# A GRU over 2048 sequences with vocabulary logits: another order of lanes and half lanes, and other places for the logits units

### What is the reference?

```python
V, H, B, T = 12500, 128, 2048, 50            # emb_table is (V, H)
x = emb_table[input_ids]                     # (B, T, H)
xp = x @ kernel + b_i                        # (B, T, 3H)
def step(h, xt):
    rec = h @ rec_kernel + b_r
    xz, xr, xh = split(xt, 3); rz, rr, rh = split(rec, 3)
    z = sigmoid(xz + rz); r = sigmoid(xr + rr)
    hh = tanh(xh + r * rh)
    return z * h + (1 - z) * hh
last = state at position sum(mask) - 1       # (B, H)
logits = last @ emb_table.T                  # (B, V), float32
```

### What was edited?

Lane 0 runs first, alone, as two alternating halves. Then whole steps of lane 1 alternate with steps of the halves of lane 2, then whole steps of lane 2 with steps of the halves of lane 3, and the halves of lane 3 finish alone. There were 150 whole and 100 half blocks, of which 50 and 100 in the part with split; there are 75 and 250, with 25 and 100 in that part. The blocks still carry 300 units: 100 beside lane 1, 100 beside lane 2 and 100 in the last stretch, there one in front of each block and one more behind every third; none is copied early in the last stretch.

```diff
-    lanes = [(lane, 0, LANE) for lane in range(LANES)]
-    a, b = (3, 0, HALF), (3, HALF, HALF)
-    order = [lanes[0], lanes[1]] * T + [lanes[2], a, lanes[2], b] * (T // 2) + [a, b] * (T - T // 2)
+    def halves(lane):
+        return [(lane, 0, HALF), (lane, HALF, HALF)]
+
+    half = T // 2
+    order = halves(0) * T
+    second = len(order)
+    for i in range(T):
+        order += [(1, 0, LANE), halves(2)[i % 2]]
+    third = len(order)
+    a, b = halves(3)
+    for i in range(T - half):
+        order += [halves(3)[i % 2], (2, 0, LANE)]
+    fourth = len(order)
+    gone = [order.count(h) for h in (a, b)]
+    for i in range(gone[1], T):
+        order += [b, a] if gone[0] + i - gone[1] < T else [b]
 
     def units(g):
-        if g < 2 * T:
+        if g < second:
             return 0, 0, False
-        return (1, 1, False) if order[g][2] == LANE else (2, 0, True)
-
-    return order, 2 * T, units, [range(0, 4), range(4, 6), range(6, 8)]
+        if g < third:
+            return (1, 1, False) if order[g][2] == LANE else (0, 0, False)
+        if g < fourth:
+            return (1, 1, False) if order[g][2] == LANE else (2, 0, True)
+        return 1, int((g - fourth) % 3 == 2), False
+
+    return order, third, units, [range(2 * lane, 2 * lane + 2) for lane in range(LANES)]
```

### Where does the old version spend its time?

How to read it: one execution, slowest core, us unless ns; L and a number is a source line. 1 busy time by engine, 2 the same in 40 slices (tenths; PEclk the granted TensorE clock), 3 DMA queues, 4 the chain that set the end, 5 groups by cost and what they waited for, 6 DMA issues and landing times.

```text
span 1377.0 us, 17546 instructions
## 1 busy us (share of the span) xinstructions
PE 1135.3 (82%) x6031; PEld 820.2 (60%) x6031; DVE 797.3 (58%) x1481; ACT 680.3 (49%) x1203; POOL 769.1 (56%) x812
## 2 busy tenths in 40 slices
PE   6966787777768787787788888988888889999998
PEld 6943344444434443344467767776767667888875
DVE  6634455445445445454566666676766666777654
ACT  3533333333333333333355665656656657788744
POOL 0046666666666666666666666666666665656000
PEclk9988988989989889988999999999999999999999
DMA  8964454555455555455467778787877778999599
GB/s 256 382 242 143 140 153 144 153 143 149 141 147 146 149 145 147 139 154 144 135 203 245 250 245 249 240 256 237 253 248 243 251 240 258 294 291 295 211 356 331
DMA packets 127495, 294.29 MB, mean 214 GB/s; under 512 B 18096, under 2 KB 33456, under 8 KB 127408
## 3 DMA queue, kind: packets, MB, share of 16 engines
q0 software_dynamic: 51200, 157.34, 40.2%
q1 hardware_dynamic: 76208, 135.84, 27.9%
HBM read 171.30 MB, written 121.81 MB: 213 GB/s over the span
## 4 chain that ended last, share of the span: by engine, by line
PE 45%; another core or an unknown queue 14%; ACT 13%; issue 12%; DVE 10%; DMA 5%; POOL 0%; SPq 0%; DVEq 0%; ACTq 0%
PE r_ps L448 5%; PE c_ps L440 5%; ACT logits L582 5%; DVE c_ps L723 4%; PE c_ps L448 4%; PE z_ps L448 3%; ACT table_rows L590 3%; DMA out_dram<-logits 3%; PE r_ps L440 3%; PE x_ps L473 3%; PE x_ps L475 3%; PE x_ps L474 3%; DVE c_ps L732 2%; ACT table_rows L599 2%
## 5 line engine op out<-in xcount | busy, mean ns | idle before, releaser
L390 POOL DMA_INDIRECT gathered<-gate_table,index x800 | 767.2, 959 | 505.8 <-issue 207.7
L440 PE MATMUL c_ps<-ident,gathered 128*128 128x128 f32 x800 | 119.6, 264 | 207.1 <-DVE c_ps L723 171.0
L592 ACT ACTIVATE z_ps<-z_ps,zr_bias 128x512 f32<-128x512 f32 (+1 forms) x250 | 144.9, 579 | 273.2 <-remote 133.4
L440 PEld LDWEIGHTS c_ps<-ident,gathered 128*128 128x128 f32 x800 | 90.0, 144 | 305.7 <-DVE c_ps L723 229.4
L723 DVE SCALAR_TENSOR_TENSOR c_ps<-c_ps,bias_sb,table_rows 128x512 f32<-128x512 f32 (+1 forms) x250 | 162.4, 650 | 177.9 <-ACT table_rows L590 70.7
L590 ACT ACTIVATE table_rows<-r_ps,zr_bias 128x512 f32<-128x512 f32 (+1 forms) x250 | 151.3, 605 | 189.3 <-remote 75.8
L728 DVE TENSOR_TENSOR table_rows<-z_ps,state 128x512 f32<-128x512 f32 (+1 forms) x250 | 145.0, 580 | 158.6 <-ACT z_ps L592 112.7
L732 DVE SCALAR_TENSOR_TENSOR c_ps<-z_ps,table_rows 128x512 f32<-128x512 f32 (+1 forms) x250 | 147.9, 591 | 133.2 <-ACT table_rows L599 86.2
L582 ACT ACTIVATE logits<-x_ps,nan_row 128x512 f32<-128x512 f32 (+1 forms) x325 | 207.6, 680 | 34.7 <-DMA out_dram<-logits 14.9
L599 ACT ACTIVATE table_rows<-c_ps,bias_sb 128x512 f32<-128x512 f32 (+1 forms) x250 | 150.8, 603 | 120.6 <-PE c_ps L440 71.4
L735 DVE TENSOR_TENSOR state<-table_rows,c_ps 128x512 f32<-128x512 f32 (+1 forms) x250 | 145.5, 582 | 26.1
(11 more groups left out here) (97 smaller groups left out, 1589.9 us busy)
## 6 DMA issues: line engine op xcount, KB each, us to landing
out_dram<-logits SPq DMA_DIRECT2D x192, 512.0 KB
gate_table<-table_rows SPq DMA_DIRECT2D x24, 768.0 KB, 5.3
gathered<-gate_table,index POOLq DMA_INDIRECT x800
emb_rows<-in_L_rec_emb_table_dram SPq DMA_DIRECT2D x48, 256.0 KB, 5.6
out_dram<-logits SPq DMA_DIRECT2D x8, 213.0 KB
logits<-in_r_input_ids_dram SPq DMA_DIRECT2D x1, 400.0 KB, 5.1
logits<-in_r_input_mask_dram SPq DMA_DIRECT2D x1, 400.0 KB, 6.3
gate_table<-table_rows SPq DMA_DIRECT2D x2, 192.0 KB, 9.3
```

The source lines that it names most:

```text
L390: nc.gpsimd.indirect_dma_start(tile_rows(slot, n).bitcast(F32), None, table, bass.IndirectOffsetOnAxis(ap=index[:, tile, b.t:b.t + 1], axi ...
L440: turned = nc.tensor.matmul(bank[:, n * P:(n + 1) * P].bitcast(F32R), tile_rows(slot, k)[:, gate * H:(gate + 1) * H], ident[:], is_transpo ...
```

### How long did it take before?

| | |
|---|---|
| time, median of 3 runs | 1379.77 us (1378.78 to 1380.39) |
| profiled execution | 1378.82 us, span 1377.0 us |
| mean granted TensorE clock | 0.938 |
| busy TensorE (PE) | 1135.3 us, 82% |
| busy weight loads (PEld) | 820.2 us, 60% |
| busy VectorE | 797.3 us, 58% |
| busy ScalarE | 680.3 us, 49% |
| busy GpSimd | 769.1 us, 56% |
| new state written, first and last start | 98.5 us and 1298.6 us |

### Faster or slower?

Change in run time: +1.4%.

The kernel after the change takes 1397.95 us (median of 10 runs, 1396.99 to 1404.17), against 1380.08 us for the kernel before (median of 10, 1376.58 to 1385.04). The ratio is 1.0135, with a 95% interval of 1.0116 to 1.0155: 1.35% slower, about 18 us. The profiled execution after the change took 1390.12 us, 8 us less than the median, at a granted clock of 0.972 where the ten timed runs had 0.950 to 0.960; the traces therefore show only about 11 of the 18 us.

A forecast was written before the change was run, and what follows sets the result against it. It took the step's VectorE/ScalarE chain to bound the first stretch, with TensorE also limiting later ones; 350 + 420 + 225 + 218 gave 1213 us against 1185 priced, some 1200 spanned, before: about 10 us lost, 1389 us, range 1335 to 1425.

The forecast's parts named there:

- It waits for the step's own chain through VectorE and ScalarE: Old first stretch, two whole lanes: 5.8 us a block, TensorE busy 77%, waiting for the step's chain through VectorE and ScalarE.
- The estimate of the chain itself: Half block: tanh, two VectorE operations and scaling 1.83 us; with transposes and handovers 2.5, with vocabulary work near 2.9.
- The first stretch: New order, 100 halves: TensorE idler than before, 3.5 us each, 350 us.
- the second: New order, 50 unsplit pairs with two units: waits as in the old second stretch, 8.4 us each, 420 us.
- the third: New order, 25 pairs like the old second stretch: 225 us.
- the last: New order, 75 halves with one or two units: bound by VectorE and ScalarE as much as TensorE, 2.9 us each, 218 us.
- TensorE work of 6.8 us a pair: New second stretch, unsplit pairs with two units: TensorE work 3.6 + 1.8 + 1.4 = 6.8 us.
- a sum of 1213: Whole recurrence in the new order: the four estimated stretches together take 1213 us.
- about 10 us of loss: Whole kernel: loss left from 1213 against 1185 for the old stretches, which in fact spanned some 1200; opening and end stay.
- the 1185: Old recurrence: 100 x 5.8 + 50 x 9.0 + 50 x 3.1 = 1185 us for its three stretches.
- The units keep the clock full at 8 us a pair: Rival, second stretch: full clock, 8 us a pair; first stretch near its 2.9 us chain; about 1330 us; faster 0.38.
- no better than 0.89: New first stretch, 100 halves: granted clock no better than 0.89, with 3.5 us a half block.

### Why the direction was right and the bound wrong

The forecast was 1389 us, in a range of 1335 to 1425, and slower with a chance of 0.55; measured were 1397.95 us, a ratio of 1.0135 (1.0116 to 1.0155). Direction and range held, but the loss was put at 9 us (1389 against 1380) and came to 18. The direction, called at hardly better than even, came out of terms that were wrong on both sides, so it is partly luck.

**The main cause.** The number of gathers sets the pace of the recurrence, before the change and after it: 800 gathers of 128 rows, about 1.5 us each, 1200 us of recurrence before and 1216 after, with 1.46 to 1.60 us per gather in each of seven stretches of very different blocks. The new order adds much work to a step, since 150 half blocks take the place of 75 whole ones. With every second gather left out and the other engines' instructions kept, a half costs 2.5 us where a whole costs 3.9, and the work shows: 1090.3 us with the old order and 1192.7 with the new one, a loss of 102 us. With all gathers most of it is covered by the time that the gathers take anyway, and 18 us are left. Only the last stretch of the old order, at 1.60, is also near TensorE's limit: TensorE is 96% busy there, and with half of the gathers it went from 159.6 to 149.7 us and no further.

**Where what is left lies.** In the profiled runs the first lane took 308 us in halves, and half of the old stretch of two whole lanes, which had the same number of gathers, took 583.7 / 2 = 292. The rest of the recurrence, 600 gathers, took 908 us in either kernel (446.4 + 229.0 + 232.2 after, 291.9 + 456.8 + 159.6 before). So the 16 us lie, by this cut, in the first lane; the profiled executions differ by only 11 us, since the first new state comes 5 us earlier after the change. Here are its start and what follows, cut at the new state of the ninth half block (before the change, of the fifth whole one), first after the change and then before it. The columns are the stretch, its length, the busy us of PE, PEld, DVE, ACT and POOL, the clock, the DMA share and GB/s:

```profile
93.90:131.00 37.10, 20.71 (x105) 15.31 (x103) 15.57 (x37) 11.69 (x26) 23.57 (x26) 0.77 0.53 151
131.00:395.90 264.90, 195.31 (x1158) 149.21 (x1156) 161.45 (x378) 129.71 (x290) 166.72 (x178) 0.99 0.53 153
```

```profile
98.50:129.80 31.30, 19.12 (x83) 10.26 (x81) 12.51 (x20) 9.21 (x15) 19.93 (x22) 0.84 0.50 147
129.80:669.50 539.70, 411.68 (x1765) 226.11 (x1766) 268.46 (x395) 192.60 (x301) 350.76 (x371) 0.89 0.51 146
```

The first 16 gathers' worth of blocks took 37.1 us in place of 31.3, a loss of 6. Behind them the halves ran at 264.9 / 178 = 1.49 us per gather and the whole blocks at 539.7 / 372 = 1.45, which makes 7 us over the other 184 gathers of a lane. The remaining 4 us come of the halving: the old start has 8 us more than its 16 gathers at 1.45, and half of the old stretch holds half of that. With the old order kept and only its first stretch cut into halves, the kernel was slower by a ratio of 1.0111, or 14 us, and the first of its two lanes showed the same: 38.6 us for the start, then 1.49 us per gather. The second lane, without the start and without the vocabulary, ran at 1.46. The 7 us by which the profiled execution after the change fell short of the difference of the medians cannot be placed by a trace.

**"It waits for the step's own chain through VectorE and ScalarE": wrong, and the step that failed.** This was said of the first stretch, from TensorE's 77% and the waits booked to VectorE. The forecast made it 3.5 us a half block, and 3.1 were measured. It was not so in either order. When the products of the second stretch were made in parts, VectorE's work there rose from 228 to 305.7 us and the stretch went from 446 to 443; when all were, a half block of the first stretch stayed at 3.1 us with 240 us of VectorE work in place of 181. The estimate of the chain itself was fair: 2.5 us for a half block without extras and 2.9 with the vocabulary spread over all, where with half of the gathers the blocks without extras took 2.33 us and all together 2.5. It was only not what the kernel waited for. The whole block takes 3.9 us by TensorE's work alone (100% busy with half of the gathers) and took 5.8.

**The terms.** The first stretch was put at 350 us and took 308; the second at 420 and took 446; the third at 225 and took 229; the last at 218 and took 232. So the forecast had 58 us of loss in the first lane (350 against 292) and 45 us of gain in the rest (863 against 908), where the runs had 16 and none. In the second stretch its TensorE work of 6.8 us a pair, with 1.4 us for the two units, measured 7.4 (372.1 / 50). The errors of 42, 26, 14 and 4 us with different signs left a sum of 1213 that is right to 3 us, and it would be a mistake to read the sum as proof of its terms. Nor does the "about 10 us of loss" follow well from it: 1213 is 13 us above the 1200 that the old stretches spanned and 28 above the 1185 to which the forecast's own prices add up for them. A rate per gather would have given all four stretches: at 1.5 us they are 300, 450, 225 and 225.

**"The units keep the clock full at 8 us a pair", the way to 1330 us: did not happen.** The pair took 8.9 us with two units, where the old one took 9.1 with four. Taking units away, or making the products in parts, does not shorten a stretch much when six gathers of 1.5 us stand behind every pair.

**The clock.** It was taken as no better than 0.89 in the first stretch. It rose to 0.96 there after the change, and in the old order it was 1.00 as soon as half of the gathers, and with them TensorE's idle time, were gone: 75 to 77% busy at 0.88 to 0.89 with all gathers, 100% at 1.00 with half. The Trainium skill says in "TensorE: Matmul & The Clock Gate", Part 1, section "What's actually happening", that the slow state is the default and that activity releases it. The trace agrees: in the 13.4 us from 98.0 to 111.4 us after the change TensorE is busy 3.8 us and the clock is 0.53. The low clock goes with the stops and did not set the time of the first stretch: with the same TensorE instructions the first stretch took 309.6 us at 0.96 and, with short rows, 309.0 at 0.92.

**What a gather costs.** One instruction takes 0.95 us on GpSimd and 0.30 us pass before the next, so 1.25 us when GpSimd runs freely; the kernel pays 1.46 to 1.60. GpSimd's throughput alone is therefore not the limit either: it waits for TensorE between runs of gathers. Nor do the rows come too late. In the first stretch after the change the last packet of a gather ends at most 3.8 us after its instruction starts, while GpSimd issues it some 20 us before the block scales its c, and in the whole kernel TensorE's wait for gathered rows before they are turned into the bank of r, the first it does in a block, is 9 us:

```profile
L458 PE MATMUL r_ps<-ident,gathered 128*128 128x128 f32 x800 | 118.1, 246 | 9.1 <-DMA gathered<-gate_table,index 9.1
```

What the traces show instead is that the others stand still while GpSimd issues gathers back to back. It is plainest at the start, where GpSimd fills the ring of buffers almost without a wait (kernel after the change: what each engine did in 13.4 us, then the instructions that end the stop):

```profile
98.00:111.40 13.40, 3.78 (x12) 2.59 (x12) 1.77 (x4) 1.64 (x4) 10.35 (x11) 0.53 0.55 154
```

```profile
110.50 0.95 POOL L408 DMA_INDIRECT gathered<-gate_table,index  x1 [0.30 <-issue]
111.90 0.49 DVE L741 SCALAR_TENSOR_TENSOR c_ps<-c_ps,bias_sb,table_rows 128x256 f32<-128x256 f32 x1 [6.97 <-remote]
112.45 0.50 PE L458 MATMUL c_ps<-ident,gathered 128*128 128x128 f32 x2 [8.94 <-issue]
```

Eleven gathers start in that time; TensorE is busy 3.8 us, VectorE 1.8 and ScalarE 1.6, and one half block takes 11.6 us, though its rows had landed 15 us before. With half of the gathers the first 8 half blocks took 24 us, not 37. With each row cut to a third of its bytes and all 800 gathers kept the kernel took 1385.3 us, 1.0161 of the kernel before on that chip, and the instruction still 0.95 us, although the DMA engines spent a third of the time on the gathers (in the first stretch they were busy 0.22 of the time; with half of the gathers it was 0.37, and that run was the fast one). The Trainium skill, "DMA: Bandwidth & Descriptors", section "SWDGE vs HWDGE vs iDMA", says that GpSimd itself computes a pair of descriptors for each DMA operation. The unchanged 0.95 us agrees with that if each row is an operation, which no run here shows. Open stays how a gather holds up the others: TensorE's signals come late (2.03 us from the scaled c to tanh, where half of the gathers gives 0.45), while its records show work. The bytes and the busy time of the DMA engines are ruled out; whether it is the instructions on GpSimd or the number of rows was not told apart.

### What carries over to other kernels?

Before pricing a reordering by the engines' work, divide each stretch by the count of everything that it must do a fixed number of times, gathers above all: if the quotient is the same in stretches of unlike work, that count may be the bound, even where its engine shows 60% busy and nobody is booked as waiting for it. Leave out half of it to find out. Work added under such a bound looks almost free (102 us became 18), and costs its full price once the bound is lifted; so lift the bound first, and judge the order after. A sum that comes out right is no check on its terms.

### What did the runs show that was not expected?

- A pace of 1.43 to 1.60 us per gather of 128 rows, in eight kinds of stretches, above the 1.25 us at which GpSimd issues them without a wait, although behind the start of the recurrence the rows of the first stretch lie ready over 15 us before their block scales its c.
- While GpSimd issues gathers back to back at the start (11 in 13.4 us), the other engines all but stand still; the first 8 half blocks take 37 us, and 24 with half of the gathers.
- Halving the number of gathers took 290 us from the kernel before; cutting their bytes to a third left the kernel after where it was.
- Stops of 1 to 2 us in which tanh and the next gather wait for TensorE and are released by something "remote", while TensorE's records place the awaited work earlier; in the trace with half of the gathers they are all but gone.
- The waits book such time to "DVE c_ps" or "issue", which pointed at the step's chain although adding a third to VectorE's work (181 to 240 us) changed nothing.
